# Four doubled norms merged, and a convolution's cross-half taps moved, in a four-layer decoder

### What is the reference?

```python
def _layernorm(x, axis=-1, eps=1e-05):
    m = jnp.mean(x, axis=axis, keepdims=True)
    v = jnp.var(x, axis=axis, keepdims=True)
    return (x - m) / jnp.sqrt(v + eps)

def _L1_attn_ref(x, delta, alpha, beta, gamma, omega):      # x: 16 x 64 x 128, seq_len = 16
    ...
    k = jnp.einsum('dnl,dn->dl', kernel, gamma * scale)
    residual = x * omega
    ...
    out = jnp.fft.irfft(x_f * k_f, n=n_fft)[..., :seq_len]  # causal convolution with k
    return jax.nn.silu(jnp.transpose(out, (2, 0, 1)) + residual)

def _L2_attn_ref(x, ln_scale, ln_bias, wq, wk, wv):
    xn = _layernorm(x, ln_scale, ln_bias)                   # its own, eps 1e-6, of an x already normed
    ...
```

### What was edited?

Norms 6 and 9, whose outputs were only the inputs of norms 7 and 10, go. Norms 7 and 10 read `x` themselves: with v the variance of `x` and e the two small constants, their reciprocal root is taken of v(1 + e2) + e1 e2, in place of v + e. This takes away 4 of the 28 norm halves. In the convolution, the 15 pieces of half 1 that read half 0 are computed by a new step `early` in four groups, put behind steps of half 1 that come before its own norm is there; the 8 pieces that read half 1 stay, in two groups in place of four, so that the transposes and the sum behind them come before the first experts, where they were inside them. Places in the schedule close up.

```diff
--- before.py
+++ after.py
@@ -102,14 +102,17 @@
 NF = {1: F1 // P, 2: F2 // P}
 
 
-AFTER = {1: ("o", A0), 2: ("o", X0), 3: ("f0",), 4: ("cv",), 5: ("o1", 1), 8: ("o2",), 9: ("o1", 2), 13: ("o", X3)}
-EPS = {7: 1e-6}
-FROM_Y = (7, 10)
+AFTER = {1: ("o", A0), 2: ("o", X0), 3: ("f0",), 4: ("cv",), 5: ("o1", 1), 8: ("o2",), 10: ("o1", 2), 13: ("o", X3)}
+EPS = 1e-5
+EPS_AGAIN = {7: 1e-6, 10: 1e-5}
 
 
 
 
 CUT1, CUT2 = 12, 6
+
+
+EARLY = ((8, 1, 2), (3, 4, 5, 6, 7), (9, 10, 11), (12, 13, 14, 15))
 PLACES = {
     "A0 input, half 1": [0, 1],
     "A0 queries keys values, half 1": [2, 3, 4],
@@ -125,16 +128,16 @@
     "M1 first splits": [30, 31, 33],
     "small L0 L1, half 1 begins": [34, 35, 36, 37, 39, 40, 41, 42, 43, 44, 45, 46],
     "M1 gates, half 0": [1],
-    "small L0 L1, half 1 goes on": [3, 4, 5, 6, 7, 8, 10, 10, 11, 12, 13],
+    "small L0 L1, half 1 goes on": [3, 4, 5, 6, 7, 8, 10, 10, 11],
     "padding mask": [5],
     "M1 gates, half 1": [1],
-    "A2 input, half 0": [3, 4, 5, 6, 7, 8, 9, 10],
-    "A2 input, half 1": [0, 1, 2, 3, 4, 5, 6, 7],
-    "small L2, half 0": [10, 11, 12, 13, 14, 15, 16, 17, 18, 19, 20, 21, 22, 23],
+    "A2 input, half 0": [3, 4, 5, 6, 8, 9],
+    "A2 input, half 1": [0, 1, 2, 3, 4, 5],
+    "small L2, half 0": [10, 11, 12, 13, 14, 15, 16, 17, 18, 19, 20, 21],
     "M2 first splits": [14, 19, 19],
     "small L2, half 1 begins": [18, 19, 20, 21, 23, 24],
     "M2 gates, half 0": [1, 4, 4],
-    "small L2, half 1 goes on": [3, 4, 5, 6, 7, 7, 9, 10],
+    "small L2, half 1 goes on": [3, 4, 5, 6, 7, 8],
     "L3 constants": [7, 8, 10, 10, 11, 12],
     "M2 gates, half 1": [1, 2, 3],
     "A3 norm, half 0": [3, 4, 5, 6],
@@ -211,13 +214,17 @@
         return [[("q", a, c), ("k", a, c)], [("spread", a, c)], [("v", a, c)]]
 
     def small1(c):
-        return ([[("o", X0, c)]] + ln(2, c) + [[("bias", 2, c), ("f0", c)]] + ln(3, c)
-                + [[("conv", c, i)] for i in range(2 * (c + 1))] + [[("cv", c)]]
-                + ln(4, c) + [[("qkv1", 1, c)], [("s1", c)], [("o1", 1, c)]] + ln(5, c) + [[("ysplit", 1, c)]])
+        chain = ([[("o", X0, c)]] + ln(2, c) + [[("bias", 2, c), ("f0", c)]] + ln(3, c)
+                 + [[("conv", c, i)] for i in range(2)] + [[("cv", c)]]
+                 + ln(4, c) + [[("qkv1", 1, c)], [("s1", c)], [("o1", 1, c)]] + ln(5, c) + [[("ysplit", 1, c)]])
+        if c:
+            for i, at in enumerate((1, 2, 5, 6)):
+                chain[at].append(("early", i))
+        return chain
 
     def small2(c):
         return ([[("o2", c)]] + ln(8, c) + [[("qkv1", 2, c)], [("s2", c)], [("p2", c)], [("o1", 2, c)]]
-                + ln(9, c, False) + ln(10, c) + [[("ysplit", 2, c)]])
+                + ln(10, c) + [[("ysplit", 2, c)]])
 
     def queries3(G):
         q = lambda w, i: ("qk3", G, w, i)
@@ -256,11 +263,11 @@
     experts(1, 0, fills)
     fills = {}
     place(fills, "M1 gates, half 1", [[("gate", 1, 1)]])
-    place(fills, "A2 input, half 0", ln(6, 0, False) + ln(7, 0) + project(A2, 0))
+    place(fills, "A2 input, half 0", ln(7, 0) + project(A2, 0))
     experts(1, 1, fills)
 
     fills = {}
-    place(fills, "A2 input, half 1", ln(6, 1, False) + ln(7, 1) + project(A2, 1))
+    place(fills, "A2 input, half 1", ln(7, 1) + project(A2, 1))
     place(fills, "small L2, half 0", small2(0))
     place(fills, "M2 first splits", [[("split", 2, 0)], [], [("split", 2, 1)]])
     place(fills, "small L2, half 1 begins", small2(1)[:CUT2])
@@ -965,10 +972,8 @@
 
                     L, c = args
                     n, ts = nth("stats", L, c), range(HT * c, HT * (c + 1))
-                    if L in FROM_Y:
-                        dve.wait_ge(ln_y, HT * (nth("apply", L - 1, c) + 1))
-                    elif L in (6, 11):
-                        freed(dve, ("m", 1 if L == 6 else 2, c, E - 1))
+                    if L in (7, 11):
+                        freed(dve, ("m", 1 if L == 7 else 2, c, E - 1))
                     elif L == 12:
                         for t in ts:
                             read(dve, ("o3", t))
@@ -976,21 +981,24 @@
                         read(dve, AFTER[L] + (c,))
                     else:
                         dve.wait_ge(ld_x[c], 16)
-                    src = y if L in FROM_Y else x
                     for t in ts:
-                        v.bn_stats(bst[:, t, :], src[:, t, :]).then_inc(ln_stat, 1)
+                        v.bn_stats(bst[:, t, :], x[:, t, :]).then_inc(ln_stat, 1)
                     for i, t in enumerate(ts):
                         dve.wait_ge(ln_stat, HT * n + i + 1)
                         v.bn_aggr(mv[:, t, :], bst[:, t, :]).then_inc(ln_mv, 1)
                     dve.wait_ge(ln_mv, HT * (n + 1))
                     sl = slice(HT * c, HT * (c + 1))
-                    v.tensor_scalar(ve[:, sl], mv[:, sl, 1], EPS.get(L, 1e-5), None, ALU.add).then_inc(ln_ve, 1)
+                    if L in EPS_AGAIN:
+
+                        v.tensor_scalar(ve[:, sl], mv[:, sl, 1], 1.0 + EPS_AGAIN[L], EPS * EPS_AGAIN[L],
+                                        ALU.mult, ALU.add).then_inc(ln_ve, 1)
+                    else:
+                        v.tensor_scalar(ve[:, sl], mv[:, sl, 1], EPS, None, ALU.add).then_inc(ln_ve, 1)
                 elif kind == "apply":
                     L, c = args
                     dve.wait_ge(ln_rstd, nth("stats", L, c) + 1)
-                    src = y if L in FROM_Y else x
                     for t in range(HT * c, HT * (c + 1)):
-                        v.tensor_scalar(y[:, t, :], src[:, t, :], mv[:, t, 0:1], rstd[:, t:t + 1],
+                        v.tensor_scalar(y[:, t, :], x[:, t, :], mv[:, t, 0:1], rstd[:, t:t + 1],
                                         ALU.subtract, ALU.mult).then_inc(ln_y, 1)
                 elif kind == "k" and args[0] == X3:
                     a, c = args
@@ -1078,19 +1086,32 @@
 
                     c, part = args
                     t0, t1 = c * HALF, (c + 1) * HALF
-                    taps = HB * (c + 1)
                     if part == 0:
                         dve.wait_ge(tapped, 1)
                         read(dve, ("lnT", 3, c))
-                        link(v.tensor_scalar(oT[:, t0:t1], ycv[:, t0:t1], kl[:, 0:1], None, ALU.mult))
+                        if c == 0:
+                            link(v.tensor_scalar(oT[:, t0:t1], ycv[:, t0:t1], kl[:, 0:1], None, ALU.mult))
+                        else:
+                            link(v.scalar_tensor_tensor(oT[:, t0:t1], ycv[:, t0:t1], kl[:, 0:1], oT[:, t0:t1],
+                                                        ALU.mult, ALU.add))
                     for l in range(max(4 * part, 1), 4 * part + 4):
-                        o = max(t0, l * S)
-                        ins = v.scalar_tensor_tensor(oT[:, o:t1], ycv[:, o - l * S:t1 - l * S], kl[:, l:l + 1],
+                        o = t0 + l * S
+                        ins = v.scalar_tensor_tensor(oT[:, o:t1], ycv[:, t0:t1 - l * S], kl[:, l:l + 1],
                                                      oT[:, o:t1], ALU.mult, ALU.add)
-                        if l < taps - 1:
+                        if l < HB - 1:
                             link(ins)
                         else:
                             ins.then_inc(conv, 1)
+                elif kind == "early":
+
+                    for l in EARLY[args[0]]:
+                        o, n = max(HALF, l * S), min(T, HALF + l * S)
+                        src = ycv[:, o - l * S:n - l * S]
+                        if l == HB:
+                            dve.wait_ge(tapped, 1)
+                            link(v.tensor_scalar(oT[:, o:n], src, kl[:, l:l + 1], None, ALU.mult))
+                        else:
+                            link(v.scalar_tensor_tensor(oT[:, o:n], src, kl[:, l:l + 1], oT[:, o:n], ALU.mult, ALU.add))
                 elif kind == "qkv1":
                     n, c = args
                     key = ("v1", n, c)
@@ -1375,7 +1396,7 @@
                     else:
                         act.wait_ge(tap_arg, 1)
                         a_.activation(kg[:, 0, :, :], kg[:, 0, :, :], ACT.Exp).then_inc(tap_exp, 1)
-                elif kind == "conv" and args[1] == 2 * args[0] + 1:
+                elif kind == "conv" and args[1] == 1:
                     c = args[0]
                     act.wait_ge(conv, c + 1)
                     a_.activation(oT[:, half(c)], oT[:, half(c)], ACT.Silu).then_inc(convact, 1)
```

### What did one profiled run look like?

How to read it: one execution, slowest core, us unless ns; L and a number is a source line. 1 busy time by engine, 2 the same in 40 slices (tenths; PEclk the granted TensorE clock), 3 DMA queues, 4 the chain that set the end, 5 groups by cost and what they waited for, 6 DMA issues and landing times. The chain is left out here.

```text
span 776.9 us, 11592 instructions
## 1 busy us (share of the span) xinstructions
PE 629.1 (81%) x4252; PEld 480.4 (62%) x4260; DVE 524.3 (67%) x1291; ACT 353.3 (45%) x734; POOL 244.8 (32%) x178
## 2 busy tenths in 40 slices
PE   3777999765999978766999989797987869878644
PEld 1345666544787755554888867676875648646422
DVE  6577776758768587655783474858559696486565
ACT  3545664422434537543343335253264434554436
POOL 5112343410233222341222235353136355232200
PEclk9989999866999999977999999999999899999865
DMA  9001000000122120010122314250022400000000
GB/s 344 15 8 75 0 1 1 1 1 1 51 72 81 42 109 1 0 41 0 43 82 82 116 46 110 82 141 9 1 62 51 100 9 3 1 1 1 0 0 28
DMA packets 17294, 35.24 MB, mean 45 GB/s; under 512 B 1747, under 2 KB 12118, under 8 KB 16982
## 3 DMA queue, kind: packets, MB, share of 16 engines
q1 hardware_dynamic: 17238, 34.50, 15.1%
HBM read 25.58 MB, written 0.52 MB: 34 GB/s over the span
## 5 line engine op out<-in xcount | busy, mean ns | idle before, releaser
L574 PE MATMUL score<-parts 128*128 128x512 f32 x576 | 159.8, 415 | 10.7 <-DVE pr L1185 6.2
L1496 POOL TENSOR_TENSOR pr<-pr,rc 128x512 f32<-128x512 f32 x80 | 83.5, 1044 | 195.8 <-DVE rc L927 195.8
L1418 ACT ACTIVATE pT<-score 128x512 f32<-128x512 f32 x96 | 57.0, 597 | 147.3 <-PE score L574 145.6
L574 PEld LDWEIGHTS score<-parts 128*128 128x128 f32 x576 | 104.6, 195 | 30.8 <-DVE pr L1185 6.0
L1185 DVE TENSOR_TENSOR pr<-score,pT 128x512 f32<-128x512 f32 x96 | 65.8, 689 | 84.6 <-ACT pT L1418 84.4
L1512 POOL TENSOR_TENSOR parts<-moe,parts 128x512 fp32r<-128x512 f32 (+1 forms) x32 | 59.8, 1870 | 173.2 <-ACT parts L1406 173.2
L574 PEld LDWEIGHTS ptb<-pT,vb 128*128 128x128 f32 (+1 forms) x768 | 78.5, 183 | 47.0 <-ACT pT L1341 35.4
L574 PEld LDWEIGHTS ptb<-moe,pr 128*128 128x128 f32 x768 | 100.6, 195 | 7.8 <-issue 2.4
L574 PE MATMUL ptb<-pT,vb 128*128 128x128 f32 (+1 forms) x768 | 87.8, 274 | 19.8 <-ACT pT L1341 19.6
L574 PE MATMUL ptb<-moe,pr 128*128 128x128 f32 x768 | 102.5, 279 | 0.0
L1346 ACT ACTIVATE pr<-pr 128x512 f32<-128x512 f32 x80 | 50.3, 629 | 103.5 <-DVE pr L932 103.4
(11 more groups left out here) (203 smaller groups left out, 939.1 us busy)
## 6 DMA issues: line engine op xcount, KB each, us to landing
moe<-in_w SPq DMA_DIRECT2D x16, 768.0 KB, 4.4
vb<-km SPq DMA_DIRECT2D x64, 128.0 KB, 2.4
moe<-in_w SPq DMA_DIRECT2D x16, 384.0 KB, 3.4
moe<-in_w3qkv SPq DMA_DIRECT2D x1, 1536.0 KB, 6.4
sB<-in_packB SPq DMA_DIRECT2D x1, 1024.5 KB, 9.0
sA<-in_packA SPq DMA_DIRECT2D x1, 899.5 KB, 5.0
km<-in_wf SPq DMA_DIRECT2D x1, 768.0 KB, 4.4
x<-in_x SPq DMA_DIRECT2D x2, 256.0 KB, 4.2
```

The costliest lines, as they stand in the source:

```text
L574: return nc.tensor.matmul(o, l, r, start=first, stop=last, **kw)
L1418: a_.activation(sg[:, k % 2, :], score[2 * (k % 2)][:, :], ACT.Silu).then_inc(silued, 1)
L1496: p_.tensor_tensor(p3, p3, spread(rc[:, g % 4, :], [[1, 8], [0, S]]), ALU.mult).then_inc(normed, 1)
```

### What were the times without the change?

| | us |
|---|---|
| time, median of 3 runs (lowest, highest) | 777.81 (772.69, 778.62) |
| span of the profiled execution | 776.9 |

### What was predicted before the run?

The prediction took the change to act where VectorE works in program order between two stages and TensorE waits for it. Sum: 777.8 + 4.5 - 1 - 2.6 - 0.5 - 1 = 777.2; forecast 777 us, range 769.5 to 783.

### Did it help?

Run time went up by 2.2%.

The changed kernel took 792.14 us (median; 789.75 to 796.7) beside 778.21 us for the kernel before: 1.0216 times as long, 95% interval 1.0164 to 1.0268. It is slower, clear of noise; whether by more than 2% the interval leaves open.

A forecast was written before the change was run, and what follows sets the result against it.

The forecast's parts named there:

- the start of the first experts: Small steps before the first experts: early taps delay the other half's applications and TensorE's products; loss 4 to 5 us.
- -1 us inside them: First experts, TensorE busy 83.3 of 88 us: 0.6 us of transposes and some waits leave; gain about 1 us.
- the norm at the third attention's start: On VectorE's path: statistics 0.86 us, aggregation 0.4 and application 1.44 us go; 2.6 us gained.
- the norms inside the experts: Two removed norms inside the experts, where TensorE is the limit: about 1 us gained together.
- The way to slower that the prediction named: Early taps delay both halves in full, 7.7 us less the 2.91 us gap, norms give nothing in experts: about 783 us.
- The norm at that attention's end: End of the third attention: about 0.5 us gained, as the other half's chain ends later anyway.
- the prediction had 4.1 us: Gain from the removed norms: 2.6 us at the third attention's start, 0.5 at its end, 1 inside the experts.

### Why was the prediction wrong: places closed up against the engines' order?

The prediction was no change, 777 us; the kernel came out 2.2% slower, 792.14 us against 778.21. The main cause is the move of the convolution's taps: with it alone the time is 2.0% over the kernel before (790.94 against 774.47 us, on another chip), with the merged norms alone 0.7% (778.1 against 774.47 us). And of the convolution's loss, the larger part is the places in the engines' order, and not the seven more operations: 8.0 us were added ahead of the first experts and 4.4 us inside them, of which 5.3 and about 4 us went away when only places were altered.

Every term of the prediction's sum was off in the same direction: +4.5 us for the start of the first experts became +8.0, -1 us inside them became +4.4, -2.6 us for the norm at the third attention's start became +0.6, and -1 us for the norms inside the experts became +2.4. The work that leaves had been priced, and the places that close up behind it had not. The way to slower that the prediction named, the taps' delay in full and no gain from the norms, ended at 783 us and has neither of the waits inside the experts.

**The start of the first experts: right in kind, too small.** The prediction said that early taps would stand ahead of the other half's applications and delay TensorE's products, and gave 4 to 5 us. From the second attention's output product to the first expert product it took 8.0 us more. That the cause is the one named was shown by moving the same taps behind those applications, into VectorE's waits of 2.9 and 3.4 us: the stretch fell from 37.45 to 32.11 us, against 29.47 before the change. The forecast times of 191 us for the experts' split and 195.7 us for the first hidden product came close (191.55 and 195.89 us), but by luck: this execution ran 2.0 us ahead when the stretch began, so the shifts were 8.0 and 6.1 us, where 5.5 and 4 had been forecast. The prediction left out two additions. The convolution's function and transposes now come ahead of the copy and the split that the experts need, where ScalarE had done them behind (183.70 us for the copy, 190.59 for the function); this goes with the 2.6 us that no place of the taps removed, though no run put it back alone. And the five taps took 3.78 us, not 2.9, while they ran beside a GpSimd addition of 1.31 us; where they ran behind it they took 2.89 us.

**Inside the first experts: the step that failed.** The prediction gave a gain of 1 us, from the work that leaves. It did not look at the places that were closed up behind it. The application of norm 5, half 1, and its transposes had steps 11 and 12 and now share step 10. TensorE comes to the transposes as soon as its expert product is issued, and VectorE has the application still ahead of it: 3.39 us of waiting, where there were 0.18, and then products of 1.92 and 2.20 us in place of 1.05 and 1.63, as the granted clock was 0.66 from 227 to 232 us and 1.00 in the stretches of 5 us around it. With the transposes one step later the wait is 1.13 us, and the first half of these experts, from their first product to the gate result of half 1, takes 52.59 us in place of 56.44 (52.06 before the change). That TensorE was busy 83.3 of 88 us there was read as a reason for a gain; it also meant that a wait added is paid in full.

**The norm at the third attention's start: no gain.** The prediction gave 2.6 us, as VectorE works there without a gap. The statistics and the application did go, but the stretch, up to the load of the feed-forward weights, went from 53.18 to 53.78 us, and it lay between 53.2 and 54.2 us in all five other kernels with merged norms. (In the one kernel with the taps moved and all norms kept it took 54.56 us, so a gain of up to 0.8 us is not excluded.) The two rounds of this attention that held the norm's work had lasted 3.17 and 3.27 us and now last 2.7, as rounds without it did before, in which VectorE waits 0.69 us for ScalarE's exponential: 1.0 us gained, and not 2.6. And the spreading of the keys, two steps earlier in the order, now waits 2.69 us for ScalarE's copy where it waited 0.97 us, so that the 1.0 us is lost again. This is read from the two traces; no run took the two apart.

**The norm at that attention's end: no gain to be seen.** 0.5 us was predicted. From the load of the feed-forward weights to the first weight load of the second experts it took 45.3 to 45.4 us in the executions in which TensorE kept its clock longer, with and without the merged norms, and 48.2 to 49.0 us in the others, again with and without.

**The norms inside the experts: a small gain and a larger loss.** Where norm 6 left the first experts, their second half fell from 39.78 to 39.38 us, and to 39.37 to 39.40 us in every kernel with merged norms. In the second experts, the places closed up behind norm 9 put norm 10's transposes in the step of another product and its split ahead of the sum of absolute weights. There it ran beside a GpSimd split of 2.39 us and took 2.47 us in place of 0.68, the sum behind it came late, and TensorE waited 1.84 us for it, after 0.79 us for the application. The first half of the second experts grew from 67.88 to 70.65 us. With the norms alone merged it took 70.67 us, and 67.60 us when the transposes and the split got later places.

Sum of the terms: 8.0 + 4.4 - 0.4 + 0.6 + 2.8 = 15.4 us, against 13.9 us between the medians. The third attention's end is left out: it was 2.9 us shorter, which is the difference between the two groups of executions above, in both of which there are kernels with merged norms.

Not settled: with all three groups of places altered (taps, norm 5's transposes, norm 10's transposes and split), 1.0% over the kernel before is left, and the stretches account for about 3 of the 7.7 us. With only the norms merged, and norm 10's transposes and split put later, the ratio was 1.0042 (0.9995 to 1.0090): the interval leaves at most 0.4 us to be won by the merged norms here, where the prediction had 4.1 us.

### What carries over to other kernels?

When a step is taken out of a schedule that all engines walk, look at the neighbours that close up. A producer on one engine and its consumer on another, put into the same step, made the consumer wait here, 3.39 us in a stage where TensorE is the limit, where the work that left had been priced at 1 us. Work moved earlier helps only if it lies in the order right before a wait of its own engine; ahead of what another engine is waiting for, it costs its length, and the old wait moves along. Busy time taken from an engine in a loop over several engines becomes idle time, unless the loop's other parts are shorter too: of 2.6 us taken from the third attention, 1.0 us showed, and a wait two rounds on took it back.

### What did the runs show of the hardware?

**VectorE and GpSimd side by side.** A VectorE subtraction with two inputs in SBUF took 0.68 us alone and 2.47 us when a GpSimd operation of 2.39 us ran from 0.47 us before it. A reduction of one input took 1.74 us in both traces, also where a GpSimd split of 2.39 us ran beside it from 388.91 us:

```profile
388.76 1.74 DVE L1041 TENSOR_REDUCE ws<-km 128x3 f32<-128x1536 f32 x1
388.91 2.39 POOL L1512 TENSOR_TENSOR parts<-moe,parts 128x1024 fp32r<-128x1024 f32 x1 [2.02 <-ACT parts L1406]
```

The Trainium skill's "GPSIMD Engine Reference", Specifications, says that GpSimd's way into SBUF is shared with VectorE and that VectorE operations with two SBUF inputs, or in a mode that uses both ports, contend for it. These rows agree.

**The clock at the end of the third attention differs between executions.** The same product of eight matmuls, behind nearly the same waits (0.69 and 0.78 us), took 2.07 us in the profiled run with only the norms merged and 1.16 us in the one with norm 10's places altered, which is the same program up to there:

```profile
339.01 2.07 PE L577 MATMUL ptb<-pT,vb 128*128 128x128 f32 x8 [0.69 <-ACT pT L1345]
```

```profile
340.50 1.16 PE L577 MATMUL ptb<-pT,vb 128*128 128x128 f32 x8 [0.78 <-ACT pT L1345]
```

The granted clock was 0.50 (1.2 GHz) in the slower run from 337 to 343 us and 1.00 (2.4 GHz) in the faster one from 338.3 to 344.5 us, in both after rounds in which TensorE had been idle about 0.8 and 1.4 us at a time. From the load of the feed-forward weights to the first weight load of the second experts the two took 48.96 and 45.40 us; a part of that lies at the start of the second experts, where one product of six matmuls took 2.91 us in the slower run and 1.66 us in the other. The Trainium skill's "TensorE: Matmul & The Clock Gate", What's actually happening, says that the point at which the clock changes differs from run to run of one kernel; these two runs agree. So a difference of some 3 us between two single profiles is no evidence on the change unless it can be placed in a stretch that the change touches.
